# Context products of two cross attentions, made in earlier stages and kept in DRAM

### What does this kernel compute?

```python
def _L3_xattn_ref(x, context, Wq, Wk, Wv, Wo, bo):
    q = (x @ Wq).reshape(B, S, HEADS, DIM_HEAD).transpose(0, 2, 1, 3)
    k = (context @ Wk).reshape(B, L, HEADS, DIM_HEAD).transpose(0, 2, 1, 3)
    v = (context @ Wv).reshape(B, L, HEADS, DIM_HEAD).transpose(0, 2, 1, 3)
    attn = jnp.einsum('bhsd,bhld->bhsl', q, k) * scale
    attn = jax.nn.softmax(attn, axis=-1)
    out = jnp.einsum('bhsl,bhld->bhsd', attn, v)
    out = out.transpose(0, 2, 1, 3).reshape(B, S, INNER)
    return out @ Wo + bo
```

### What was edited?

A class `Kept` makes the keys and values of a cross attention during another stage: TensorE in three pieces for each double, ScalarE copies both banks to a staging buffer in SBUF, and a DMA stores them to DRAM. Layer 2's are made in the ternary feed-forward, four doubles after each group's units; layer 3's in the expert stage, spread over the routing. The two cross attentions no longer make doubles. They load a group's keys and values from DRAM; the first group's come with the stage's tables. Layer 1's cross attention is as before.

```diff
-def cross_attention(k, layer, heads, wo_name, bo_name):
+def cross_attention(k, layer, heads, wo_name, bo_name, kept=None):
...
+        if kept is None:
+            wk, c = ctx_weights_twice(k, stack, f"{layer}_Wk", W)
+            wv, d = ctx_weights_twice(k, stack, f"{layer}_Wv", W)
+        else:
+            kT.append(sb(k, stack, "kT", [P, 4, GT]))
+            v.append(sb(k, stack, "v", [P, GROUP, 512]))
+            c, d = [(kT[0][:, :, :], kept.keys[0])], [(v[0][:, :, :], kept.values[0])]
...
         def double_in(s):
+            if kept is not None:
+                return None
...
             def _(sp):
                 fetch_next(k, sp)
+                if kept is not None:
+                    for half in range(1, HALVES):
+                        if half >= 2:
+                            sp.wait_ge(s_["scored"], GROUP * (half - 1))
+                        sp.dma_start(kT[half % 2][:, :, :], kept.keys[half]).then_inc(s_[f"keys_in{half % 2}"], 16)
+                        if half >= 2:
+                            sp.wait_ge(s_["mixed"], GROUP * (half - 1))
+                        sp.dma_start(v[half % 2][:, :, :], kept.values[half]).then_inc(s_[f"values_in{half % 2}"], 16)
...
+class Kept:
+    JOBS = [(kind, g, i) for g in range(GROUPS) for kind in ("keys", "values") for i in range(2)]
+    PIECES = 3 * len(JOBS)
...
+    def piece(self, pe, number, banks, free):
+        nc, k = self.k.nc, self.k
+        job, part = divmod(number, 3)
+        kind, g, i = self.JOBS[job]
+        if part == 0 and free:
+            pe.wait_ge(self.took, free)
+        if kind == "keys":
+            sides = [(self.wk[:, :, sl(2 * i + n)], k.ctxT[:, :, sl(g, GT)]) for n in range(2)]
+        else:
+            sides = [(k.ctxT[:, :, sl(g * GROUP + 2 * i + n)], self.wv[:, :, :]) for n in range(2)]
+        if part < 2:
+            stationary, moving = sides[part]
+            nc.tensor.matmul(banks[part], stationary[:, 0, :], moving[:, 0, :], start=True, stop=False)
+            return
+        for n, (stationary, moving) in enumerate(sides):
+            rows = sl(n, 64)
+            last = nc.tensor.matmul(banks[n], stationary[rows, 1, :], moving[rows, 1, :], start=False, stop=True)
+        last.then_inc(self.made, 1)
+
+    def take(self, act, job, banks, staging):
+        act.wait_ge(self.made, job + 1)
+        if job >= self.RING:
+            act.wait_ge(self.stored[job % self.RING], 16 * (job // self.RING))
+        for n in range(2):
+            last = self.k.nc.scalar.activation(staging[:, job % self.RING, n, :], banks[n], ACT.Copy)
+        last.then_inc(self.took, 1)
+
+    def store(self, sp, job, staging):
+        kind, g, i = self.JOBS[job]
+        sp.wait_ge(self.took, job + 1)
+        dst = (self.keys if kind == "keys" else self.values)[g][:, 2 * i:2 * i + 2, :]
+        sp.dma_start(dst, staging[:, job % self.RING, :, :]).then_inc(self.stored[job % self.RING], 16)
...
 (expert stage, l2_ffn)
+        LATE = 10
+        def kept_pair(job):
+            return (4, 5) if job in (1, 3) else (2, 3) if job >= LATE and job % 2 == 0 else (6, 7)
...
                 fetch_next(k, sp)
+                for job in range(len(kept.JOBS)):
+                    kept.store(sp, job, staging)
                 for i in range(TILES + 4):
...
+                landed(k, pe)
+                context(6)
                 for pair in range(BATCH // 2):
...
                     if pair >= 1:
                         route(pair - 1)
+                    context(1)
                 route(BATCH // 2 - 1)
...
+                pe.wait_ge(kept.took, 4)
                 for i in range(STEPS):
+                    context(1)
                     pe.wait_ge(s["counted"], i + 1)
...
+                context(kept.PIECES)
+                pe.wait_ge(kept.took, len(kept.JOBS))
...
             def _(act):
+                for job in range(2):
+                    kept.take(act, job, kept_banks(job), staging)
                 act.wait_ge(s["measured"], 1)
...
+                    if pair in (3, 6):
+                        kept.take(act, 1 + pair // 3, kept_banks(1 + pair // 3), staging)
...
+                for job in range(4, len(kept.JOBS)):
+                    kept.take(act, job, kept_banks(job), staging)
...
 (ternary feed-forward, l1_ffn)
+                sp.wait_ge(s["ternary"], 1)
+                for dst, src in kept_tables:
+                    sp.dma_start(dst, src).then_inc(s["late_context"], 16)
                 fetch_next(k, sp)
+                for job in range(len(kept.JOBS)):
+                    kept.store(sp, job, staging)
+                kept.all_stored(sp)
...
+                def context(slot):
+                    if slot == 0:
+                        pe.wait_ge(s["late_context"], 16 * len(kept_tables))
+                    for job in kept_in(slot):
+                        if job == 4 * slot:
+                            first = JOBS.index(jobs_of(slot)[0])
+                            for earlier in JOBS[max(0, first - 2):first]:
+                                job_taken(pe, earlier)
+                        if job == 4 * slot + 1:
+                            pe.wait_ge(s["multiplied"], UNITS * (slot + 1) - DEEP + 1)
+                        for part in range(3):
+                            kept.piece(pe, 3 * job + part, kept_banks(job), job - 1 if job % 4 >= 2 else 0)
...
+                    for slot in range(GROUPS):
+                        if job in jobs_of(slot)[:2]:
+                            pe.wait_ge(kept.took, 4 * (slot + 1))
...
                         for m in range(UNITS):
                             unit(slot, m)
+                        context(slot)
                     for job in jobs_of(slot):
                         make(job)
...
                     if slot + 1 < GROUPS:
                         root(slot + 1)
+                    for job in kept_in(slot):
+                        if job == 0:
+                            act.wait_ge(s["ternary"], 2)
+                        kept.take(act, job, kept_banks(job), staging)
                     for job in jobs_of(slot):
...
-              cross_attention(k, "L3_xattn", 8, "L3_xattn_Wo", "L3_xattn_bo"), l3_ffn(k)]
+              cross_attention(k, "L3_xattn", 8, "L3_xattn_Wo", "L3_xattn_bo", k.kept["L3_xattn"]), l3_ffn(k)]
...
+        k.kept = {layer: Kept(k, stack, layer, ring) for layer, ring in (("L2_xattn", 2), ("L3_xattn", 4))}
```

More of the change, by code:

```diff
@@ L1 @@
 from contextlib import ExitStack, contextmanager
+import itertools
 from itertools import count
@@ L781, in cross_attention @@
         wq, a = weights(k, stack, f"{layer}_Wq", KD, W)
-        wk, b = ctx_weights_twice(k, stack, f"{layer}_Wk", W)
-        wv, c = ctx_weights_twice(k, stack, f"{layer}_Wv", W)
-        wo, d = weights(k, stack, wo_name, T, DIM)
+        wo, b = weights(k, stack, wo_name, T, DIM)
         bo = sb(k, stack, "bo", [P, DIM])
+        kT, v = [], []
+        if kept is None:
[5 more added lines that the diff above has]
+            c, d = [(kT[0][:, :, :], kept.keys[0])], [(v[0][:, :, :], kept.values[0])]
         yield a + b + c + d + [(bo[:, :], k.w[bo_name])]
+        while len(kT) < 2:
+            kT.append(sb(k, stack, "kT", [P, 4, GT]))
+            v.append(sb(k, stack, "v", [P, GROUP, 512]))
         xT = [k.xT, sb(k, stack, "xT", [P, KD, GT])]
-        qT, kT = ([sb(k, stack, n, [P, 4, GT]) for _ in range(2)] for n in ("qT", "kT"))
-        v = [sb(k, stack, "v", [P, GROUP, 512]) for _ in range(2)]
+        qT = [sb(k, stack, "qT", [P, 4, GT]) for _ in range(2)]
         oT = sb(k, stack, "oT", [P, 2, 4, P])
@@ L827, in cross_attention @@
         slots = range(-1, UNITS + 1)
-        order = {("keys", 0, 0): 0, ("keys", 0, 1): 1}
+        order = {("keys", 0, 0): 0, ("keys", 0, 1): 1} if kept is None else {}
         for s_ in slots:
@@ L833, in cross_attention @@
         names = ("scored read step exped summed scaled turned copied mixed taken query_made query_took double_made "
-                 "first_took second_took projected added measured rooted normed xturned x_took biased")
+                 "first_took second_took projected added measured rooted normed xturned x_took biased keys_in0 keys_in1 values_in0 values_in1")
         with phase(k, "cross", names) as (block, s_):
@@ L845, in double_took @@
                 def double_took(job):
-                    pe.wait_ge(s_["first_took"], order[job] + 1)
-                    pe.wait_ge(s_["second_took"], order[job] + 1)
+                    kind, half, _ = job
+                    if kept is None:
+                        pe.wait_ge(s_["first_took"], order[job] + 1)
+                        pe.wait_ge(s_["second_took"], order[job] + 1)
+                    elif half:
+                        pe.wait_ge(s_[f"{kind}_in{half % 2}"], 16 * ((half + 1) // 2))
                 def double(kind, half, i):
@@ L911, in turn_x @@
                         bank = second_bank
```

(88 more changed lines are left out.)

### What does the profiler show before the change?

The page is one execution under the profiler, slowest core; times in us unless marked ns, Lnnn a source line. Parts: engine busy times, 40 slices in busy tenths (PEclk is TensorE's granted clock), DMA queues, the critical chain, the costliest instruction groups (busy, mean ns, idle before and its releaser), DMA issues. The chain is left out here.

```text
span 3759.0 us, 54978 instructions
## 1 busy us (share of the span) xinstructions
PE 3230.7 (86%) x18722; PEld 1876.0 (50%) x18722; DVE 2198.9 (58%) x4515; ACT 1786.7 (48%) x4145; POOL 1014.6 (27%) x1177
## 2 busy tenths in 40 slices
PE   5978659999798999657999997567999999998988
PEld 3655448887566566334555565343333333324645
DVE  5764455456555565776555365335888888864530
ACT  5956623333132444344454342012777777775421
POOL 2544545425410222143434321122111111112200
PEclk9988759999888999878888997687999999999989
DMA  9200056657310000200000200122000000000000
GB/s 324 67 9 1 1 221 208 202 179 213 116 47 1 12 1 1 76 17 8 1 1 1 95 1 8 51 83 93 9 18 18 18 18 18 18 1 25 1 0 23
DMA packets 153954, 206.96 MB, mean 55 GB/s; under 512 B 21763, under 2 KB 135044, under 8 KB 151844
## 3 DMA queue, kind: packets, MB, share of 16 engines
q1 hardware_dynamic: 139860, 165.71, 13.9%
q0 software_dynamic: 13824, 37.77, 3.2%
HBM read 115.19 MB, written 88.21 MB: 54 GB/s over the span
## 5 line engine op out<-in xcount | busy, mean ns | idle before, releaser
L3980 DVE TENSOR_REDUCE peaks<-ps 128x1 f32<-128x1024 f32 x512 | 608.8, 1221 | 149.6 <-PE ps L3926 144.4
L4008 ACT ACTIVATE attn<-ps 128x512 f32<-128x512 f32 x1024 | 535.4, 601 | 118.2 <-PE ps L3917 116.6
L3926 PE MATMUL ps<-keys,queries 96*128 96x512 bf16 x1024 | 396.7, 393 | 19.8 <-DMA keys<-parts 16.1
L3917 PE MATMUL ps<-queries,keys 99*128 99x512 bf16 x1024 | 390.5, 385 | 3.5 <-ACT attn L4008 2.7
L3939 PE MATMUL ps<-attn,head_values 128*32 128x512 f32 x2048 | 272.3, 604 | 0.0
L3917 PEld LDWEIGHTS ps<-queries,keys 99*128 99x128 bf16 x1024 | 99.2, 98 | 306.6 <-ACT attn L4008 222.5
L1115 POOL TENSOR_TENSOR attn_w<-attn_w,attn_share 128x512 f32<-128x512 f32 x128 | 130.7, 1042 | 446.0 <-DVE attn_share L987 446.0
L1837 PE MATMUL ps<-experts,tileT 128*128 x884 | 229.8, 382 | 0.0
L2040 DVE COPY normed<-ps 128x256 f32<-128x256 f32 x221 | 93.7, 424 | 183.4 <-PE ps L1853 181.6
L1755 POOL DMA_INDIRECT rows<-expert_rows,index x128 | 122.3, 955 | 159.4 <-DVE normed L2040 100.2
L1743 POOL DMA_INDIRECT routed_rows<-rows,index x128 | 126.9, 992 | 138.6 <-DVE normed L2040 100.9
(11 more groups left out here) (635 smaller groups left out, 7064.3 us busy)
## 6 DMA issues: line engine op xcount, KB each, us to landing
tile_in<-routed_rows SPq DMA_DIRECT2D x244, 128.0 KB, 2.3
expert_rows<-normed SPq DMA_DIRECT2D x221, 128.0 KB, 2.2
routed_rows<-zeros SPq DMA_DIRECT2D x2, 8064.0 KB, 44.9
experts<-in_L_ffn_experts SPq DMA_DIRECT2D x4, 3072.0 KB, 20.8
routed_rows<-zeros SPq DMA_DIRECT2D x1, 12160.0 KB, 62.2
experts<-in_L_ffn_experts SPq DMA_DIRECT2D x8, 1024.0 KB
parts<-parts SPq DMA_DIRECT2D x48, 128.0 KB, 1.9
queries<-parts SPq DMA_DIRECT2D x96, 64.0 KB, 2.2
```

Of the source, the lines that this page charges most:

```text
L3917: nc.tensor.matmul(bank(("score", n)), keys[h % 3][0:DEEP, sl(kt)], queries[h % 3][0:DEEP, sl(c, CHUNK)], start=True, stop=True).then_inc( ...
L3926: last = nc.tensor.matmul(k.ps[:, SB + p % PB, :], queries[h % 3][0:ROWS, sl(t)], keys[h % 3][0:ROWS, sl(c, CHUNK)], start=True, stop=True)
L3980: v.tensor_reduce(peaks[:, r % 2, i // 2, i % 2:i % 2 + 1], k.ps[:, at:at + 2, :], AX.XY, ALU.max).then_inc(s["maxed"], 1)
L4008: nc.scalar.activation(attn[:, n % RING, :], bank(("score", n)), ACT.Exp, scale=1.0 / 16.0).then_inc(s["read"], 1)
```

### How long did it take before?

| | us |
|---|---|
| median of three runs | 3757.13 |
| profiled execution, its time | 3760.77 |
| its span | 3759.0 |
| TensorE matmul busy | 3230.7 (86%) |
| VectorE busy | 2198.9 (58%) |
| ScalarE busy | 1786.7 (48%) |
| GpSimd busy | 1014.6 (27%) |
| DMA, mean over the span | 55 GB/s |
| granted TensorE clock, mean share of full speed | 0.906 |

### What happened to the run time?

The edit saved 1.7% of the run time.

| | before | after |
|---|---|---|
| median, us (8 runs each) | 3756.55 (3752.69 to 3760.29) | 3695.09 (3682.57 to 3702.35) |
| ratio | | 0.9831, 95% interval 0.9816 to 0.9847 |
| profiled execution / its span, us | 3760.77 / 3759.0 | 3688.13 / 3686.3 |

The kernel is 1.7% faster: 61.5 us between the medians. The profiled execution after is one of the quicker ones, so the two traces lie 72.7 us apart, and a stage that the diff doesn't touch can differ between them.

What follows compares the result with a forecast made beforehand. The prediction took TensorE to bound the two cross attentions. Cross attentions -79 us, ternary stage +18 and expert stage +8 gave 3757 - 79 + 18 + 8 = 3704 us, range 3687 to 3725.

Steps and rivals of the forecast that it cites:

- Each cross attention loses 39.5 us: Layers 2 and 3: about 13.8 context products of 2.87 us go from each cross attention on TensorE, 79 us in all.
- the first of the 16 products: Start of each cross attention: the first context product hides behind the LayerNorm, so it was left out of the gain.
- The softmax chain stays under the 6.7 us a unit that TensorE keeps: Cross attentions: the VectorE and GpSimd chain takes some 6 us a unit, under TensorE's 6.7 us.
- The loads of keys and values are not seen: Cross attentions: loads of 2 MB a group of rows have over 25 us each time and should stay hidden.
- The ternary stage pays 18 us: Ternary feed-forward: two groups lose 5.6 us each, the last 10 us, less some 3 us for the clock: +18 us.
- the first group cost nothing: Ternary feed-forward: the first group has slack for its four products, as VectorE is still making the third table.
- The expert stage pays 8 us: Expert stage: pieces fit waits, except eight of about 0.95 us in a loop without idle time; with stores, +8 us.
- The other two terms: The cross attentions' gain of 79 us and the ternary stage's cost of 18 us.
- may return most of it: Expert stage's loop: a warmer clock may return most of the cost of eight pieces of about 0.95 us.
- The strongest way to the other side: Both hosts at half clock: 46 us more in ternary, 26 in expert stage, searches 15; 3791 us; slower overall given 0.04.

### Why was the prediction right, and where its terms were off?

The forecast was 3704 us (3687 to 3725), 53 us faster; the kernel takes 3695.09 us against 3756.55, 61.5 us faster. The direction, the mechanism and the range held. The main cause is shown: TensorE sets the pace of these two cross attentions, and the context products were 34 us of each one's time. With the products' matmuls alone put back there, unread and without the copies, the kernel took 3764.09 us, 69 us more than the changed one, and a unit went from 6.58 back to 9.55 us.

- *Each cross attention loses 39.5 us, 13.8 of its 16 context products at 2.87 us each: 79 us in all.* Measured 37.1 and 37.5 us, 74.6 in all. The step that failed is small: the first of the 16 products was counted as worth nothing since it hid behind the LayerNorm. It was worth something: it kept TensorE's clock up. Without it TensorE waits 5.15 us, and the first two queries take 3.78 and 3.76 us at the 1.2 GHz level in place of 1.98. The Trainium skill says of this clock, in "TensorE: Matmul & The Clock Gate", section "What's actually happening": "the default state is throttled, and activity releases the throttle." The traces agree, with 3.78 us after the wait and 1.99 us after a product in it for the same query matmuls. With that one product put back, the two stages were 5.9 and 5.5 us shorter than in the kernel after; another trace of layer 2's stage without it was only 2.7 us longer. The other fifteen products were worth what the forecast gave them: the stages with one product are 40.0 and 39.3 us shorter than those with the matmuls of all sixteen.
- *The softmax chain stays under the 6.7 us a unit that TensorE keeps.* It held: units run at 6.58 us, and TensorE waits for VectorE or GpSimd only in the first and the last units.
- *The loads of keys and values are not seen.* It held: at 124 and 65 GB/s in the two stages no steady unit waits for a DMA.
- *The ternary stage pays 18 us.* Measured 149.7, 152.7, 153.8 and 156.0 us in four traces with the products in it, against 135.9 and 136.1 without: 14 to 20 us, so the size was right. As the timeline shows it, a group's four products with the last copies take 13.1 us, where TensorE had waited 7.4 us for VectorE; the first group cost nothing, as forecast, since the stage went on to wait for VectorE there. No run separated the products from their copies in this stage. The spread goes with the clock. In the trace of 149.7 us the granted clock was 0.90 and each of the last three down projections took 3.65 us; in that of 156.0 us it was 0.86, and they took 4.92, 5.45 and 5.32 us.
- *The expert stage pays 8 us.* Measured 0.1 to 3.9 us in four traces (198.0 to 201.7 us against 197.9). This term was mis-sized, and with 0.9 us in the trace after it is most of the 9 us between forecast and time. The other two terms were off by some 4 us each, the cross attentions by too much gain and the ternary stage by too much cost, and cancelled; that was luck. Eight pieces (a piece is a third of a product) do stand in a loop without idle time, but they raised the clock: before, TensorE ran that loop for 20 us without a gap at half-clock times; with a piece for each pair of 128-token blocks, the granted clock of the routing rose from 0.51 to 0.84, four transposes fell from 1.09 to 0.60 us and eight routing matmuls from 1.71 to 0.96 us. That is 1.24 us a pair, more than the 1.10 us of a piece. The forecast had said "may return most of it" and then not taken it off. What the stage did pay is elsewhere: its first transposes come 1.4 us later, as ScalarE loads its square-root table only after copying the first two products. The stores beside the scatter cost nothing that shows: from the end of the ranking matmuls to the first tile it was 28.0 us before and after.
- *The strongest way to the other side was both hosts at half clock.* It didn't come about: granted clocks were 0.86 to 0.90 and 0.80 to 0.84 in the two hosts. Some pieces did run at half clock, 2.08 in place of 1.13 us early in the search, while the search as a whole stayed at its length (30.15 us for 14 steps before, 30.48 after), since later steps fell from 2.15 to 1.95 us. With layer 3's products alone moved, more pieces ran so, and the 14 steps took 32.11 us.
- What is left of the gain, about 1.6 us between the medians (61.5 less the 59.9 us in the touched stages of the two traces), is within the scatter of executions: 3752.69 to 3760.29 us before and 3682.57 to 3702.35 after. The traces themselves were 72.7 us apart, and 12.8 of that lay in untouched stages. The largest piece, 448.1 against 441.2 us in the state-space attention, isn't the work of the busier ternary stage ahead of it: in a trace with that stage as before, it took 442.9 us.

Moved one at a time, layer 3's products gain 37.1 us (3719.11 us) and layer 2's 26.9 us (3729.29 us). The halves differ in their hosts: an expert stage that waits for a search and a scatter takes the products for at most 3.9 us, a ternary stage that had 7 us of waiting for 13 us of work pays 17.8 of 40.3 us, nearly half of the gain, back.

### What carries over to other kernels?

Work that depends on inputs alone can leave a stage that TensorE paces and go to one that waits for another engine; its price there is what does not fit into each single wait, so compare the work with the wait between two particular instructions and not with the stage's idle share. Look at the copies too: those of the first two products put a table load into the way of the expert stage's LayerNorm. Cost it with the clock: matmuls put into an idle stretch can make the critical matmuls behind them faster, and matmuls taken out of a hidden place can make those behind them slower, as both did here. A product that hides in a wait at a stage's start may be worth leaving there.

### What was not expected of the hardware?

- One unread product of about 3 us at a stage's start made its stage 5.9 us (layer 2) and 5.5 us (layer 3) shorter than in the kernel after, but only 2.7 us shorter than another execution of layer 2's stage without it, through the clock of the matmuls behind it.
- The same run of four products left the clock up in one execution and not for long in another. After 11.9 us of the third group's products and 1.2 us of waiting, eight transposes took 0.61 us in both; then the 24 transposes and 32 down matmuls behind them took full-clock times in the trace after (0.62 us for 8 transposes, 3.65 us) and half-clock times in part in the trace with one product put back (3.11 us for 24, 4.92 us), with the same code in that stage. Executions scatter by some 20 us, after (3682.57 to 3702.35 us) as before (3749.08 to 3770.71 us in the 14 runs beside the experiments); how much of that is the clock's was not shown.
